# Two of the block's norms move from VectorE to ScalarE in an eight-core attention chain, with reordered queues and an earlier mask load

## The chip, the cores and the metric

One Trainium2 chip, eight cores, all running the same program on their own two sequences of the batch of sixteen. No core talks to another. The metric is the device time of the slowest core in microseconds (us), the median of several executions. The engines of a core are named as in the profile: PE is the matrix engine, PEld its weight load, DVE is VectorE, ACT is ScalarE, POOL is GpSimd, SP issues most DMAs.

## The reference

A chain of four attention layers over `x` (16 x 256 x 256) with a context `ctx` (16 x 120 x 256), all float32. Every core holds two sequences, called slot 0 and slot 1.

```python
x = L0(x, ctx, mask)          # RMS norms, 16 heads of 16, masked softmax, Wo, + x, RMS norm
x = L1(x, ctx, idx)           # each token attends to 3 context rows picked by idx (a gather)
# L2, post-norm block on x:
x = LN(x + SelfAttn(x));      # stage S: causal, 16 heads of 16
x = LN(x + CrossAttn(x,ctx))  # stage C
x = LN(x + FF(x))             # stage F: 256 -> 1024 -> 256, relu
# L3: 16 heads of 64 over ctx, + x, a plain layer norm, output   (stage 3)
```

`LN(y) = (y - m) * rsqrt(v + 1e-5) * g + b`, with mean `m` and variance `v` over the 256 columns of a token. The kernel makes the bare norm `XN = (y - m) * rstd` first. Its transpose goes to PE as input of the next stage, with gain and bias put on by ACT as it empties PSUM (`xT`); the untransposed `XN * g + b` is made by POOL (`residual`) and is added to the output of the next stage.

## The kernel before, in words

The whole chain is cut into steps `name.block.i` (block 0, 1, S, C, F or 3; `i` is a part of it), for each of the two slots. Below, `name.block.i/slot`, with `i` left out where there is one part. Three tables written out by hand, not worked out at run time, set every order: `ORDER` lists the steps of each slot with the PSUM bank of each (there are 8, of 2 KB a partition); `ON` says which engines take part in a step; `TURNS` says for each engine how many steps of slot 0, then of slot 1, and so on, it takes in turn. `merged(engine)` builds the queue of an engine from them. So each engine works through a fixed list of both slots' steps and waits wherever the head of its list isn't ready. A PE step also waits until the engine that reads its bank has emptied what was there before (`room`).

The steps that matter here:

- Start: `cnorm`, `cscale` (norm of the context), `xnorm`, `xscale` (norm of x), `cT`, `xT` (transposes by PE, emptied by ACT), `k`, `q`, `km` (keys masked by head, DVE), `masks` and `marksT` (mask and indices brought into form by DVE and PE), then `S.0` (scores). SP issues the loads in the order context 0, x 0, key and query weights, context 1, x 1, value weights `v0`, mask, indices, further weights. `unread(tile, n)` are n products of the identity with itself that nothing reads; PE does 3 ahead of `cT`, 3 within it, 4 ahead of `xT.0/0` and 3 ahead of `k.0/0`.
- Layer 1: POOL issues the four gathers, and does the small arithmetic of the norms (`outnorm`, `xnorm.1`).
- Stages S and C: scores `S` on PE; `M` (row maxima, DVE); `X` (maxima split in bfloat16 parts, POOL); `NT` (maxima turned, PE and ACT); `ST` (turned scores, PE, then exp by ACT); in S also `Z` (causal zeroing by POOL); `PV` (PE; DVE divides and turns); `OUT` (output product on PE; DVE adds the residual and takes statistics, `bn_stats`).
- The norm after each stage: `ln` is DVE `bn_aggr` (L1015) and `var + eps` (L1017), then POOL `pow` (L595); `scale` is two DVE instructions, one for 128 tokens each (L1022); then `xT` of the next stage on PE (L1118), emptied by ACT with gain and bias (L690); and `residual` on POOL (L600, L603).

Lines of the profile: L1046 unread products; L1102 `cT`; L1118 `xT`; L1040 products of the context; L1060 products of tokens (`q`, `qk`, `qc`, `f1`, `q3`); L1194 scores of block 0; L1215 scores of C; L1268 `NT`; L1285 and L1291 `ST`; L1329, L1331, L1334 `PV`; L1355 `OUT`; L767 and L776 exp of S and C; L813 ACT's half of `xscale`; L609 gather; L581 and L595 small arithmetic on POOL.

Of the kernel before, what the change touches and what calls it, by code (L numbers as in the profile page):

```python
# [27 lines left out]
ALU = mybir.AluOpType  # L28
ACT = mybir.ActivationFunctionType
# [5 lines left out]
P = 128  # L35
CORES = 8
HD = D // H
F = 1024
# [42 lines left out]
def last_tile(p):  # L81
# [50 lines left out]
class Step:  # L132


    def __init__(self, name, block, i, slot):
# [9 lines left out]
        2, 2, 3, 2, 2, 1, 2, 3, 3, 1, 3, 3, 1, 2, 3, 1, 1, 1, 1, 2, 2, 4, 1, 1, 1, 1,  # L145
    ],
    "act": [
        6, 1, 1, 2, 1, 3, 1, 2, 2, 1, 1, 1, 2, 1, 1, 3, 4, 1, 1, 3, 1, 2, 2, 1, 2, 3, 4, 1, 3, 3, 1, 2, 1, 1,
        3, 1, 1, 1, 3, 2, 1, 1, 1, 1, 2, 1, 1, 1, 1, 1, 4, 2, 6, 1, 2, 2, 2, 1, 1, 1, 1, 1, 3, 3, 1, 2, 1, 14,
    ],  # L150
    "dve": [
        4, 1, 2, 3, 2, 1, 2, 2, 1, 1, 1, 1, 3, 1, 1, 1, 1, 1, 2, 1, 1, 4, 2, 1, 3, 1, 1, 2, 1, 2, 1, 1, 4, 1,
        3, 1, 1, 3, 2, 1, 3, 4, 4, 5, 4, 1, 2, 3, 1, 1, 1, 5, 1, 2, 2, 1, 1, 1, 1, 1, 1, 3,
    ],
# [4 lines left out]
    ],  # L159
}  # L160


# [1272 lines left out]
```

## Time and profile before

| | us |
|---|---|
| median of 3 runs | 227.21 (226.83 to 227.97) |
| the profiled execution, its own time | 227.18 |
| its span, slowest of the 8 cores (core 7) | 225.2 |
| the other cores' spans | 221.8 to 224.8 |
| PE busy | 209.1 (93%) |
| DVE busy | 140.0 (62%) |
| ACT busy | 113.6 (50%) |
| POOL busy | 58.1 (26%) |
| granted clock of PE, mean of core 7 | 0.998 of full |

The 2.0 us between the span and the execution's own time lie outside the first and the last instruction of the core. A float32 product shows as two PE instructions of its size. PE's ends are modelled by the profile, so neighbouring rows of PE overlap by up to 0.2 us; where PE waited, the bracket of the row says how long and for whom.

### The profile page before, as it was taken

The page shows a single profiled execution, that of the slowest core. Times are in us where ns is not written, and L with a number is a line of the kernel's source. Part 1 is how long each engine was busy: PE and PEld are TensorE (multiplying, and loading weights), DVE is VectorE, ACT ScalarE, POOL GpSimd, SP SyncE. Part 2 cuts the span into 40 slices and gives each one's busy share as a digit, 9 for nine tenths or more (in the row PEclk, how much of TensorE's full clock was granted, in tenths as well). Part 3 has the DMA queues.
Part 4 walks back from the last instruction along what each step waited for, and adds up shares of the span by engine and source line. Part 5 has one row for each costly group of instructions (what it writes and reads, how often), then busy time and mean ns, then how long its engine had stood idle before and what let it go on. Part 6 is the DMA issues. An engine that isn't in the chain of part 4 may idle for free.

```text
span 225.2 us, 5001 instructions; the slowest of 8 cores (221.8 to 225.2 us)
## 1 busy us (share of the span) xinstructions
PE 209.1 (93%) x1983; PEld 161.3 (72%) x1983; DVE 140.0 (62%) x287; ACT 113.6 (50%) x323; POOL 58.1 (26%) x128
## 2 busy tenths in 40 slices
PE   6899999999999899979879999999999999999991
PEld 5878557679746467657665778868888988788780
DVE  5037576989999897576878873158144833567033
ACT  4765557645231115737237036142279678998700
POOL 3131830822000113536721135223500050000010
PEclk9999999999999999999999999999999999999999
DMA  5999936685014925757005000000000000000001
GB/s 114 270 259 342 346 134 209 198 296 192 18 28 164 226 26 88 101 53 205 3 1 189 0 3 0 3 0 0 4 0 0 3 0 0 3 1 0 3 23 70
DMA packets 26176, 20.13 MB, mean 89 GB/s; under 512 B 20718, under 2 KB 23130, under 8 KB 24874
## 3 DMA queue, kind: packets, MB, share of 16 engines
q1 hardware_dynamic: 25434, 16.67, 27.3%
q0 software_dynamic: 576, 3.15, 4.2%
q8 instruction: 16, 0.26, 0.5%
q14 instruction: 6, 0.05, 0.1%
q10 hardware_dynamic: 144, 0.01, 0.0%
HBM read 16.73 MB, written 3.09 MB: 88 GB/s over the span
## 4 chain that ended last, share of the span: by engine, by line
PE 76%; DVE 14%; issue 3%; ACT 2%; DMA 2%; POOL 1%; POOLq 0%; SPq 0%; DVEq 0%
PE PS L1060 19%; PE PS L1375 11%; PE PS L1040 10%; DVE MX L909 5%; PE PS L1285 5%; PE PS L1355 5%; PE PS L1256 4%; PE PS L1309 3%; PE PS L1300 3%; DVE US L885 3%; PE PS L1118 3%; PE PS L1334 2%; DMA X<-x 2%; PE PS L1215 2%; POOL RSTD L595 1%
## 5 line engine op out<-in xcount | busy, mean ns | idle before, releaser
L909 DVE TENSOR_REDUCE MX<-PS 128x8 f32<-128x960 f32 (+2 forms) x32 | 32.1, 1047 | 12.8 <-PE PS L1199 6.5
L1060 PE MATMUL PS<-XT,W 128*128 128x256 f32 x144 | 33.2, 383 | 0.0
L1060 PEld LDWEIGHTS PS<-XT,W 128*128 128x128 f32 x144 | 26.6, 190 | 4.3 <-issue 0.6
L1375 PE MATMUL PS<-W,WIDE 128*128 128x256 f32 x128 | 28.7, 381 | 0.0
L1375 PEld LDWEIGHTS PS<-W,WIDE 128*128 128x128 f32 x128 | 24.0, 190 | 3.6 <-ACT WIDE L751 0.4
L595 POOL TENSOR_TENSOR RSTD<-VAR,NHALF 128x2 f32<-128x2 f32 (+1 forms) x10 | 6.4, 646 | 76.1 <-DVE VAR L1017 76.1
L784 ACT ACTIVATE US<-PS,NM 128x120 f32<-128x120 f32 x64 | 22.4, 425 | 0.5 <-DVE NM L916 0.4
L1060 PE MATMUL PS<-W,XT 128*128 128x256 f32 (+1 forms) x64 | 19.4, 441 | 0.5 <-ACT XT L695 0.5
L916 DVE TENSOR_REDUCE NM<-PS 128x4 f32<-128x480 f32 x16 | 9.6, 651 | 16.1 <-PE PS L1256 16.1
L1285 PE MATMUL PS<-US 32*120 32x256 f32 (+2 forms) x256 | 16.3, 368 | 1.5 <-ACT MXT L755 0.6
L1040 PE MATMUL PS<-W,CTS 128*120 128x256 f32 (+1 forms) x48 | 17.3, 490 | 0.0
L784 ACT ACTIVATION_READ_ACCUMULATOR US<-PS,NM 128x1 f32 x64 | 17.2, 272 | 0.0
L1355 PE MATMUL PS<-W,XT 128*128 128x256 f32 x64 | 15.7, 385 | 0.9 <-ACT PT L767 0.5
L767 ACT ACTIVATE PT<-PS 128x1024 f32<-128x1024 f32 (+1 forms) x16 | 12.0, 812 | 7.5 <-PE PS L1291 7.4
L1060 PEld LDWEIGHTS PS<-W,XT 128*128 128x128 f32 x64 | 11.5, 190 | 5.7 <-issue 4.0
L617 POOL CAST MXB<-MX 128x16 bf16<-128x16 f32 x12 | 2.7, 228 | 49.0 <-DVE MX L909 48.9
L1355 PEld LDWEIGHTS PS<-W,XT 128*128 128x128 f32 x64 | 11.8, 190 | 4.3 <-issue 1.6
L1285 PEld LDWEIGHTS PS<-US 32*120 32x120 f32 (+1 forms) x256 | 10.9, 181 | 4.8 <-issue 2.4
L776 ACT ACTIVATE PT<-PS 120x1024 f32<-120x1024 f32 x8 | 7.8, 1023 | 10.9 <-PE PS L1291 10.9
L690 ACT ACTIVATE XT<-PS,SHAPE 128x256 f32<-128x256 f32 x12 | 6.1, 563 | 13.8 <-PE PS L1118 13.6
L885 DVE STREAM_TRANSPOSE US<-PS 128x512 f32<-128x512 f32 x12 | 11.6, 1028 | 1.7 <-PE PS L1060 1.7
L630 POOL TENSOR_SCALAR_AFFINE_SELECT PT<-PT 128x512 f32<-128x512 f32 x16 | 10.1, 646 | 9.6 <-ACT PT L767 9.5
(165 smaller groups left out, 385.4 us busy)
## 6 DMA issues: line engine op xcount, KB each, us to landing
W<-wall SPq DMA_DIRECT2D x9, 1024.0 KB, 7.6
scratch<-WIDE SPq DMA_DIRECT2D x6, 240.0 KB, 3.6
ROW<-rows SPq DMA_DIRECT2D x1, 1024.0 KB, 11.6
X<-x SPq DMA_DIRECT2D x2, 256.0 KB, 6.0
W<-wall SPq DMA_DIRECT2D x1, 512.0 KB, 7.9
W<-wall SPq DMA_DIRECT2D x2, 256.0 KB, 9.0
scratch<-WIDE SPq DMA_DIRECT2D x2, 256.0 KB, 2.7
VS<-scratch SPq DMA_DIRECT2D x4, 128.0 KB, 5.4
```

Of the source, the lines that this page charges most:

```text
L630: gp.affine_select(out=diagonal, in_=diagonal, compare_op=ALU.is_ge, fill=0.0, base=0, pattern=[[0, 4], [1, P]], channel_multiplier=-1).th ...
L767: act.activation(dst.rearrange("p (a m) t n -> p a m (t n)", a=2), b[:, :, 0:2 * n].rearrange("p a (m n) -> p a m n", m=2), ACT.Exp, scale ...
L784: ins = act.activation(probs(s, i)[:, own], PS[:, x.banks[i % 2], own], ACT.Exp, bias=NM[s][:, i, h:h + 1], accum_out=SUM[s][:, i // 2, 0, ...
L885: ins = dve.transpose(tile[s][:, i, :, :].rearrange("p m (a b) -> p b m a", b=HD), src[:, :, None, :].to_broadcast([P, HD, 2, HD]))
L909: dve.tensor_reduce(dst, src, AX.X, ALU.max, negate=True).then_inc(d_empty[s], 1)
L916: dve.tensor_reduce(NM[s][:, 2 * i + e, :], tiles[e], AX.X, ALU.max, negate=True).then_inc(top_ready[s], 1)
L1040: ins = pe.matmul(out, lhs[k], rhs[k], start=(k == 0), stop=(k == len(lhs) - 1))
L1060: ins = pe.matmul(out, lhs[k], rhs[k], start=(k == 0), stop=(k == 1))
L1256: ins = pe.matmul(PS[:, st.banks[e], j * C:(j + 1) * C], WIDE[s][rows, m * T + qt * P:m * T + (qt + 1) * P], K3T[s][rows, p, j, :], start= ...
L1285: pe.matmul(tiles[j][0:n, m * w:(m + 1) * w], keys, queries, start=(m == 0), stop=False, skip_group_check=True)
L1355: ins = pe.matmul(PS[:, st.banks[t], 0:D], XT[s][:, k, t * P:(t + 1) * P], WO[blk][:, k, :], start=(k == 0), stop=(k == 1))
L1375: ins = pe.matmul(b[:, 0:D], WIDE[s][:, k * T + i * P:k * T + (i + 1) * P], w[:, k, :], start=(k == 0), stop=(k == 7))
```

## The change

1. `scale.S` and `scale.C` (both slots) go from DVE to ACT. ACT computes `Identity(rstd * X + shift)`, two instructions of 128 x 256. For it DVE makes `NMEAN = -mean` (one instruction more in `ln`), and POOL, behind its `pow`, waits for its own result and makes `SHIFT = NMEAN * RSTD`. `scale.F` and `scale.3` stay on DVE. PE's `xT.C`, `xT.F` and POOL's `residual` wait for ACT's semaphore `norm_ready` in place of `x_ready`.
2. SP issues mask and indices ahead of context 1, x 1 and `v0`.
3. Unread products: 3 ahead of `cT`, 5 within it, 1 ahead of `xT.0/0`, 4 ahead of `k.0/0`: 13 as before.
4. `ORDER`, `TURNS` and the banks are written anew. (Steps named `H` in the new text belong to no engine.)

```diff
+        NMEAN, SHIFT = two("NMEAN", [P, 2]), two("SHIFT", [P, 2])
...
-            load_slot(1)
-            load("v0", "v0")
             sp.wait_ge(marks_cleared, 1)
             sp.dma_start(MROW[0:P:32, :], mask...).then_inc(marks_loaded, 16)
             sp.dma_start(IDX[:, :], idx...).then_inc(idx_loaded, 16)
+            load_slot(1)
+            load("v0", "v0")
...
                     gp.tensor_tensor(RSTD[s][:, part], VAR[s][:, part], NHALF[:, part], ALU.pow).then_inc(rstd_ready[s], 1)
+                    if blk in "SC":
+                        gp.wait_ge(rstd_ready[s], 2 + LN_NO[blk])
+                        gp.tensor_tensor(SHIFT[s][:, :], NMEAN[s][:, :], RSTD[s][:, part], ALU.mult).then_inc(shift_ready[s], 1)
...
+                if st.name == "scale" and blk in "SC":
+                    act.wait_ge(rstd_ready[s], 2 + LN_NO[blk])
+                    act.wait_ge(shift_ready[s], LN_NO[blk])
+                    for t in range(2):
+                        act.activation(XN[s][:, t, :], X[s][:, t, :], ACT.Identity, scale=RSTD[s][:, t:t + 1],
+                                       bias=SHIFT[s][:, t:t + 1]).then_inc(norm_ready[s], 1)
...
+                    if blk in "SC":
+                        dve.tensor_scalar(NMEAN[s][:, :], MV[s][:, :, 0], -1.0, None, ALU.mult)
                     dve.tensor_scalar(VAR[s][:, part], MV[s][:, part, 1], EPS_OF[4], None, ALU.add).then_inc(moments[s], 1)
-                if st.name == "scale":
+                if st.name == "scale" and blk in "F3":
...
-                    unread(bank(st)[:, 0:P], 3)
+                    unread(bank(st)[:, 0:P], 4)
...
-                                unread(b[:, 3 * P:4 * P], 3)
+                                unread(b[:, 3 * P:4 * P], 5)
...
-                        unread(PS[:, st.banks[0], 0:P], 4)
+                        unread(PS[:, st.banks[0], 0:P], 1)
```

What the new tables change in the queues, where the prediction speaks of it:

| engine | before | after |
|---|---|---|
| PE, start | k/0, q/0, marksT, cT/1, S.0.0/0 | k/0, marksT, q/0, cT/1, S.0.0/0 |
| DVE, start | xscale/0, km/0, masks, marksT | xscale/0, masks, marksT, vpad/1, km/0 |
| ACT, start | cT/0, xT/0, cnorm/1, k/0 | cT/0, cnorm/1, xT/0, k/0 |
| POOL, layer 1 | gather.1.0/1, outnorm/0, xnorm.1/0 | outnorm/0, gather.1.0/1, xnorm.1/0 |
| SP | load.Q3, load.F2, cin/1 | cin/1, load.Q3, load.F2 |
| PE, S to C | OUT.S/0, ckT/0, NT.S.1/1, ST.S.2/1, PV.S.0/1, xT.C/0, ST.S.3/1, qc/0 | OUT.S/0, NT.S.1/1, ST.S.2/1, ckT/0, PV.S.0/1, xT.C/0, ST.S.3/1, qc/0 |
| PE, further on | OUT.S/1, NT.C.1/0, ckT/1, ST.C.1/0, PV.C.0/0, xT.C/1, PV.C.1/0, qc.0/1, OUT.C/0, k3.1/1, S.C.0/1, xT.F/0, qc.1/1, f1.0/0 | OUT.S/1, NT.C.1/0, ST.C.1/0, PV.C.0/0, PV.C.1/0, xT.C/1, OUT.C/0, qc.0/1, ckT/1, k3.1/1, qc.1/1, xT.F/0, S.C.0/1, f1.0/0 |
| ACT | ckT/0, NT.S.1/1, ST.S.2/1, xT.C/0, ST.S.3/1 | NT.S.1/1, ST.S.2/1, scale.S/0, ckT/0, xT.C/0, ST.S.3/1 |
| ACT, further on | ST.C.1/0, xT.C/1, xT.F/0 | ST.C.1/0, scale.S/1, xT.C/1, ckT/1, scale.C/0, xT.F/0 |
| DVE | ln.S/1, scale.S/1, PV.C.0/0, PV.C.1/0, qc.0/1, OUT.C/0, ln.C/0, scale.C/0, k3.1/1, M.C.0/1 | ln.S/1, PV.C.0/0, PV.C.1/0, OUT.C/0, ln.C/0, qc.0/1, k3.1/1, qc.1/1, M.C.0/1 |
| POOL | ln.S/0, Z.S.2/1, Z.S.3/1, residual.S/0 | ln.S/0, residual.S/0, Z.S.2/1, Z.S.3/1 |

The bank of `ckT/0` becomes 3 (it was 6), and `ST.S.3/1` takes banks 0 to 3. From `f1.0/0` on, PE's queue holds the same steps in nearly the same order.

## Rows read from the trace of the kernel before

**Rows 1.** The page: its span, and busy time and instructions of each engine.
```profile
span 225.2 us, 5001 instructions; the slowest of 8 cores (221.8 to 225.2 us)
PE 209.1 (93%) x1983; PEld 161.3 (72%) x1983; DVE 140.0 (62%) x287; ACT 113.6 (50%) x323; POOL 58.1 (26%) x128
```
**Rows 2.** Busy time by stretch: length, PE, PEld, DVE, ACT, POOL, clock, DMA share, GB/s.
```profile
0.00:10.00 10.00, 6.71 (x30) 6.32 (x31) 3.61 (x15) 5.28 (x16) 3.02 (x19) 1.00 0.71 167
...
65.00:100.00 35.00, 31.87 (x520) 21.39 (x518) 29.28 (x42) 10.67 (x20) 8.25 (x24) 1.00 0.55 107
100.00:131.00 31.00, 27.70 (x374) 20.76 (x366) 23.52 (x53) 14.21 (x23) 11.38 (x21) 1.00 0.27 76
131.00:220.00 89.00, 88.43 (x650) 73.54 (x648) 41.44 (x95) 53.43 (x189) 18.07 (x24) 1.00 0.01 3
```
**Rows 3.** The page's chain that ended last, by engine.
```profile
PE 76%; DVE 14%; issue 3%; ACT 2%; DMA 2%; POOL 1%; POOLq 0%; SPq 0%; DVEq 0%
```
**Rows 4.** Timeline of PE, start: start, duration, line, operation, count.
```profile
7.15 1.93 PE L1046 MATMUL PS<-ID 128*128 128x128 f32 x8
8.87 1.06 PE L1118 MATMUL PS<-ID,XN 128*128 128x128 f32 x4
...
11.01 1.83 PE L1040 MATMUL PS<-CTS,W 128*128 128x120 f32 x8
...
15.40 1.09 PE L1194 MATMUL PS<-US 32*128 32x240 f32 x16
```
**Rows 5.** Timeline, ACT's half of xscale; the two context loads, issues (ns, us) and landings.
```profile
7.33 0.51 ACT L813 ACTIVATE XN<-X,RSTD 128x256 f32<-128x256 f32 x1 [0.69 <-POOL RSTD L547]
```
```profile
L429 SPq DMA_DIRECT2D CX<-ctx x2: 466/482/497, 0.8 to 2.3; - x2
...
DMA to landing us min/median/max: 2.2/5.0/7.8
```
**Rows 6.** Timeline of POOL, layer 1: the gather that is moved.
```profile
41.89 0.93 POOL L609 DMA_INDIRECT US<-scratch,ROW  x1 [0.27 <-issue]
```
**Rows 7.** Timeline of PE, stages S and C; bracket: idle before, releaser.
```profile
105.96 0.66 PE L1118 MATMUL PS<-ID,XN 128*128 128x128 f32 x4
...
109.67 1.17 PE L1215 MATMUL PS<-US 32*128 32x120 f32 x32 [0.33 <-issue]
...
113.23 1.17 PE L1215 MATMUL PS<-US 32*128 32x120 f32 x32 [0.92 <-DVE MX L909]
...
115.18 1.14 PE L1285 MATMUL PS<-US 32*120 32x256 f32 x16 [0.57 <-ACT MXT L755]
...
121.55 0.67 PE L1118 MATMUL PS<-ID,XN 128*128 128x128 f32 x4 [0.27 <-DVE XN L1022]
...
125.46 1.13 PE L1355 MATMUL PS<-W,XT 128*128 128x256 f32 x4 [0.17 <-DVE XT L971]
...
129.73 0.67 PE L1118 MATMUL PS<-ID,XN 128*128 128x128 f32 x4 [0.42 <-DVE XN L1022]
...
131.10 1.10 PE L1060 MATMUL PS<-XT,W 128*128 128x256 f32 x4
```
**Rows 8.** ACT: the exp ahead of the first norm (timeline); the group of L690.
```profile
104.58 1.94 ACT L767 ACTIVATE PT<-PS 128x1024 f32<-128x1024 f32 x2 [0.55 <-PE PS L1291]
```
```profile
L690 ACT ACTIVATE XT<-PS,SHAPE 128x256 f32<-128x256 f32 x12 | 6.1, 563 | 13.8 <-PE PS L1118 13.6
```
**Rows 9.** Groups of DVE and POOL by form: the norm's pieces (busy us, mean ns).
```profile
L1022 DVE TENSOR_SCALAR XN<-X,MV,RSTD 128x256 f32<-128x256 f32 x16 | 6.0, 410 | 6.1 <-POOL RSTD L595 6.0
```
```profile
L595 POOL TENSOR_TENSOR RSTD<-VAR,NHALF 128x2 f32<-128x2 f32 x6 | 4.2, 707 | 40.7 <-DVE VAR L1017 40.7
...
L581 POOL TENSOR_TENSOR SS<-VAR,EPS 128x2 f32<-128x2 f32 x2 | 0.4, 194 | 0.2
```
**Rows 10.** Timeline of POOL: the first half of residual.S/0, and DVE's scale.S/0.
```profile
105.27 0.73 DVE L1022 TENSOR_SCALAR XN<-X,MV,RSTD 128x256 f32<-128x256 f32 x2 [0.83 <-POOL RSTD L595]
```
```profile
109.38 1.27 POOL L600 TENSOR_TENSOR X<-XN,ROW 128x512 f32<-128x512 f32 x1
```

More of the change, by code:

```diff
@@ L144 @@
     "gp": [
-        2, 2, 3, 2, 2, 1, 2, 3, 3, 1, 3, 3, 1, 2, 3, 1, 1, 1, 1, 2, 2, 4, 1, 1, 1, 1,
+        2, 2, 3, 2, 3, 1, 1, 3, 4, 1, 2, 3, 2, 2, 2, 1, 1, 2, 1, 1, 1, 1, 1, 2, 1, 1, 1, 2,
     ],
     "act": [
-        6, 1, 1, 2, 1, 3, 1, 2, 2, 1, 1, 1, 2, 1, 1, 3, 4, 1, 1, 3, 1, 2, 2, 1, 2, 3, 4, 1, 3, 3, 1, 2, 1, 1,
-        3, 1, 1, 1, 3, 2, 1, 1, 1, 1, 2, 1, 1, 1, 1, 1, 4, 2, 6, 1, 2, 2, 2, 1, 1, 1, 1, 1, 3, 3, 1, 2, 1, 14,
[3 rows of a table added]
     ],
     "dve": [
-        4, 1, 2, 3, 2, 1, 2, 2, 1, 1, 1, 1, 3, 1, 1, 1, 1, 1, 2, 1, 1, 4, 2, 1, 3, 1, 1, 2, 1, 2, 1, 1, 4, 1,
-        3, 1, 1, 3, 2, 1, 3, 4, 4, 5, 4, 1, 2, 3, 1, 1, 1, 5, 1, 2, 2, 1, 1, 1, 1, 1, 1, 3,
+        3, 1, 1, 1, 1, 1, 1, 2, 4, 2, 1, 1, 1, 1, 3, 1, 1, 1, 1, 2, 3, 4, 2, 1, 3, 1, 1, 2, 1, 2, 1, 1, 3, 1,
+        4, 1, 1, 2, 1, 1, 3, 4, 1, 1, 4, 4, 3, 1, 2, 1, 1, 3, 1, 1, 1, 5, 1, 1, 1, 1, 1, 1, 2, 1, 1, 4,
     ],
     "pe": [
[3 rows of a table removed]
[3 rows of a table added]
     ],
@@ L361, in build @@
         moments = sem2("moments")
-        x_ready = sem2("x_ready")
+        x_ready, norm_ready, shift_ready = sem2("x_ready"), sem2("norm_ready"), sem2("shift_ready")
         residual_ready = sem2("residual_ready")
@@ L515, in _ @@
                 if st.name == "store":
-                    sp.wait_ge(x_ready[s], 8 + i)
+                    sp.wait_ge(x_ready[s], 4 + i)
                     sp.dma_start(out[s, i * P:(i + 1) * P, :], XN[s][:, i, :]).then_inc(stored[s], 16)
@@ L595, in _ @@
                     gp.tensor_tensor(RSTD[s][:, part], VAR[s][:, part], NHALF[:, part], ALU.pow).then_inc(rstd_ready[s], 1)
+                    if blk in "SC":
+                        gp.wait_ge(rstd_ready[s], 2 + LN_NO[blk])
+                        gp.tensor_tensor(SHIFT[s][:, :], NMEAN[s][:, :], RSTD[s][:, part], ALU.mult).then_inc(shift_ready[s], 1)
                 if st.name == "residual":
                     gain, shift = {"S": ("g1", "b1"), "C": ("g2", "b2"), "F": ("g3", "b3")}[blk]
-                    gp.wait_ge(x_ready[s], 1 + 2 * LN_NO[blk])
+                    if blk == "F":
+                        gp.wait_ge(x_ready[s], 3)
+                    else:
+                        gp.wait_ge(norm_ready[s], 2 * LN_NO[blk])
                     gp.tensor_tensor(X[s][:, :, :], XN[s][:, :, :], rows_of(gain), ALU.mult).then_inc(var_ready, 1)
@@ L1115, in _ @@
                         else:
-                            pe.wait_ge(x_ready[s], {"C": 2, "F": 4, "3": 6}[blk] + t)
+                            pe.wait_ge((x_ready if blk == "3" else norm_ready)[s], {"C": 1, "F": 3, "3": 2}[blk] + t)
                         for k in range(2):
```

67 rows, old and new, of tables (ON, ORDER, TURNS) are left out of this document.

## The prediction, made before the changed kernel was run

> **What bounds the kernel now.** I read the page's busy times first: PE works 209.1 of 225.2 us, DVE 140.0, ACT 113.6 [rows 1]. The chain that ended last says the same in another way: 76% of it is PE, 14% DVE, and ACT has 2% [rows 3]. Then the busy time by stretch, which shows where PE's 16 idle us lie: 3.3 in the first 10 us, 3.1 between 65 and 100, 3.3 between 100 and 131, and 0.6 in the 89 us from 131 to 220 [rows 2]. Most of the rest lies behind 220, in the last norm and the store. So from 131 us on PE's queue is full. Whatever happens earlier reaches the end only as the time at which PE begins `f1.0/0`, 131.10 us [rows 7]; the work behind it is the same after the change. The granted clock is 1.00 in all four stretches, the full 2.4 GHz. The question is what the change does to the start, to the gather stage and to the stretch 100 to 131, where the moved norms lie. The 0.42 and 0.27 us for which PE waits there on DVE's XN [rows 7] are all that the norms cost it directly.
>
> **Start.** PE does 8 instructions of unread products, 7.15 to 9.08, and only then turns x, although the second half of x is ready at 7.84 (7.33 + 0.51) [rows 4, 5]. With one product (two instructions, at 1.93 / 8 = 0.24 each) PE is free at about 7.8 and starts `xT` at 7.9. The turning takes about 0.86 (1.06 less the usual overlap), then come 4 unread products, 1.7 to 1.9 for 8 instructions, so `k/0` starts at 10.5 to 10.7 in place of 11.01. Then 1.65 for `k`, 0.3 for `marksT`, 1.75 for `q` and 0.55 for `cT/1` give 14.75 to 15.0 for `S.0.0/0`, against 15.40 [rows 4]. The queues around it: the two unread products added within `cT` fall in a time when PE waits for the normed context anyway. ACT takes `cnorm/1` ahead of `xT/0`, and context 1 lands 7.8 us after its issue at 2.3, at 10.1 [rows 5]. So ACT empties `xT/0` from 10.7 to 11.6, before `q` wants it at 12.4. DVE has `masks`, `marksT` and the clearing of a tile (`vpad/1`) ahead of `km/0` and by my count ends that level with PE. That leaves a gain of 0.4 to 0.7; I take 0.6. Bounds: 0 if context 1 or the mask lands more than 1 us later in the new SP order; 1.0 if PE gets all of the 1 us that is taken away ahead of `xT`. Afterwards PE, then the gather's chain, carry the gain on, as both begin in PE's queue.
>
> **Layer 1.** POOL issues `gather.1.0/1` between `outnorm/0` and `xnorm.1/0`. The instruction is 0.93 us [rows 6], and used to sit ahead of a wait that it filled; now the `pow` of slot 0 ends about 0.75 us later, `outscale/0` with it, and DVE reaches `OUT.0/1` and then the first gather product about 0.3 us later. DVE's timeline shows no wait in the products behind it, so I charge +0.3; bounds 0 (DVE finds it again) and 0.75 (all of it). `cin/1` goes ahead of two weight loads on SP; the weights are wanted 60 us later and the values' round trip stands behind the same steps as before, so 0. Stretch 65 to 100 has the same order on PE and DVE, other banks with the same readers: 0.
>
> **The norms.** Price first. Before: POOL's `pow` 0.71, then two DVE instructions, 0.73 together, starting right behind it [rows 9, 10]. After: DVE one small instruction more (0.08 from start to start), `pow` 0.71, `mult` 0.19 and 0.08 to start it [rows 9], then ACT. The trace has no Identity from SBUF with two scalars. Its nearest rows are L690, the same function with both scalars from PSUM, 0.56 each, 12 of them in 6.1 busy us, so 1.02 a pair [rows 8], and L813 from SBUF with one scalar, 0.51 [rows 5]. I take 1.02 for the pair; bounds 0.73, DVE's pair, and 1.13, two of 0.56 without overlap. So a norm is 0.08 + 0.27 + 0.29 = 0.64 us longer in a row where ACT is free, and DVE is rid of 0.73 us of work and 0.8 of waiting four times.
>
> The cost table of the Trainium skill (VectorE: DVE Perf Modes, on the TRN2 errata) gives a ScalarE instruction from SBUF 224 cycles and one per element at 1.2 GHz, an estimate of 0.40 us here and 0.80 a pair. The trace's 0.51 [rows 5] is above it, and the sum by the table would be 0.2 us less at each place where ACT's pair is on the path.
>
> Now the walk, in the time of the profile before.
> - `scale.S/0` sits behind the exp of `ST.S.2/1`. That starts earlier, at 104.1 (`ckT` is out of its way, 104.58 before), takes 1.94 and ends at 106.04 [rows 8]. The shift is ready at 105.6, so ACT's queue decides. ACT ends the pair at 107.06; DVE ended it at 106.0 [rows 10]. PE turned x from 105.96 without a wait [rows 7]. Now it idles 0.55 before the first half and 0.15 before the second. ACT then empties `ckT/0` (0.57), whose bank `ST.S.3/1` needs: 0.3 more.
> - `qc/0`, its DVE part and `S.C.0/0` come 0.85 late (0.15 idle). `residual.S/0` is now ahead of `Z.S.2/1` and `Z.S.3/1` on POOL. It starts at 107.1, lasts twice 1.27 [rows 10], and the Zs follow until 112.2, so PE waits 0.6 for them at `PV.S.1/1`; then 0.25 for DVE's maxima at `S.C.1/0` and 0.57 for `NT` as before [rows 7].
> - At `PV.C.0/0` the relief of DVE shows. It has no `scale.S/1` and takes the heads at once. `OUT.C/0` gets its second half at 126.0, against 125.46 [rows 7], so 0.3 of 0.85 are won back. But `xT.C/1` no longer stands between `PV.C.0/0` and `PV.C.1/0`, and PE has nothing to do during the exp of `ST.C.1/0`: 1.0 idle; then 0.45 at `OUT.C/0` and 0.1 at `xT.F/0`, where `qc`, `ckT` and `k3` cover ACT's slower norm.
>
> Idle after: 0.55 + 0.15 + 0.3 + 0.15 + 0.6 + 0.25 + 0.57 + 1.0 + 0.45 + 0.1 = 4.1. Before, six waits: 0.33 + 0.92 + 0.57 + 0.27 + 0.17 + 0.42 = 2.7 [rows 7]. So +1.4. Bounds: -2.7, if the relief of DVE closes all six; +2.6, if each of four norms also shows its 0.64 less what the cover takes, and the waits for Z double. `scale.C/1` has three `q3` products as cover, 5.2 us: 0. If that cover were gone it would cost 0.64. Behind 131 us PE's queue stays full; ACT's exps of stage 3 lie earlier than they did.
>
> **Sum.** -0.6 + 0.3 + 1.4 = +1.1, on the profiled execution's 227.18 (span 225.2 and 2.0 outside it, the median of the runs within 0.03): 228.3 us.
>
> **The rivals.**
> - Faster: DVE was the limit in 100 to 131. It is busy 23.5 of 31 us there [rows 2], and each norm also makes it wait 0.8 behind POOL; 1.5 us come off its list four times. If PE then waits only 1.3 of the 2.7, and the start gives 0.6, the time is 227.2 - 0.6 - 1.4 = 225.2, or 225.9 if layer 1 and half a wait take 0.7 back. I put the case at 225.7. For it: DVE stands in the chain with 14% [rows 3]. Against it: PE's largest wait, 0.92, is for maxima of slot 0, which come ahead of the second norm. It decides if `xT.C/0` starts before 106.3.
> - Slower by more: ACT's queue is the new wait. `scale` is behind an exp each time; if the first norm is 1.5 us late and not 1.06, and POOL's detour delays `PV.S.1/1` by 1.2, the stretch costs 2.2, and with 0.3 in layer 1 and nothing at the start the sum is 229.7. The Trainium skill (ScalarE: Activation LUTs, Rules for kernel authors) puts multiplies and adds on VectorE; what that would do here is this case.
> - Nothing: start and stretch cancel, or PE's idle time only changes place: 227.2.
>
> **How the numbers follow.** A change under about 0.5% (1.1 us) can't be told from none here. The forecast's case, 227.3 to 229.2, gets 0.45; slower by more 0.20; faster 0.20; nothing 0.15. The forecast lies on the edge of 0.5%, so its case gives 0.25 to "within" and 0.20 to "slower". Faster 0.20; within 0.25 + 0.15 = 0.40; slower 0.20 + 0.20 = 0.40. The range that holds 8 in 10 cuts the outer part of both outer cases: 225.6 to 229.9.
>
> **What would show it.** In the new profile `xT.0/0` on PE at 7.9 and `S.0.0/0` at 14.8; the second `pow` of layer 1 about 0.75 later relative to the gathers; L813's like at 0.5 us for ACT's new line; PE's `xT.C/0` with a wait of about 0.5 for ACT; POOL's residual ahead of the Zs and a PE wait at `PV.S.1/1`; a PE wait of 1.0 for an exp between the two `PV.C` of slot 0; `f1.0/0` at 131.1 + 1.1 = 132.2. It is wrong if PE's idle time in that stretch falls below 3 us, or if the waits in 65 to 100 change, which I hold equal.

## The result and the profile after

The changed kernel takes 229.65 us in the median of 10 runs (228.99 to 230.5), the kernel before 227.34 beside it (226.67 to 228.67). The ratio is 1.0097, with a 95% interval of 1.0073 to 1.0121: slower by 1.0%, 2.3 us. The forecast was 228.3, with the sign right and half the size. The time of a run, here and below, is the median of all its executions; ratios, intervals and means over cores leave out the executions in which the cores of one die ran slow. The profiled execution took 229.19 us, with a span of 227.2 on its slowest core.

The page after: its span and the busy time of each engine, which answer to [rows 1], and the chain that ended last, which answers to [rows 3].

```profile
span 227.2 us, 5014 instructions; the slowest of 8 cores (224.0 to 227.2 us)
...
PE 209.2 (92%) x1983; PEld 160.7 (71%) x1983; DVE 139.9 (62%) x283; ACT 117.7 (52%) x331; POOL 59.1 (26%) x132
...
PE 66%; DVE 19%; ACT 5%; issue 5%; POOL 2%; DMA 2%; POOLq 0%; SPq 0%; DVEq 0%; ACTq 0%
```

PE does the same work, 209.2 us against 209.1; the span is 2.0 longer. So all of it is waiting, and the chain shows for whom: PE's share falls from 76 to 66%, DVE's rises from 14 to 19, ACT's from 2 to 5. The stretches (length, then busy PE, PEld, DVE, ACT and POOL, granted clock, DMA share, GB/s), which answer to [rows 2]:

```profile
0.00:10.00 10.00, 6.48 (x33) 6.08 (x34) 4.21 (x18) 5.51 (x18) 3.05 (x19) 0.93 0.73 170
10.00:65.00 55.00, 53.91 (x423) 38.81 (x423) 39.55 (x77) 30.10 (x78) 16.79 (x39) 0.98 0.64 213
65.00:100.00 35.00, 31.52 (x505) 21.08 (x506) 29.29 (x42) 10.12 (x19) 8.11 (x24) 1.00 0.58 112
100.00:131.00 31.00, 26.45 (x350) 19.82 (x342) 22.53 (x49) 16.38 (x26) 12.27 (x25) 1.00 0.23 71
131.00:220.00 89.00, 88.56 (x677) 73.33 (x676) 41.27 (x91) 55.63 (x194) 17.16 (x23) 1.00 0.00 1
```

PE idles 4.55 us between 100 and 131, where it idled 3.30. The first 10 us have a granted clock of 0.93 on this core; we come back to that.

The start of PE, which answers to [rows 4]:

```profile
7.17 0.39 PE L1063 MATMUL PS<-ID 128*128 128x128 f32 x2
8.10 0.74 PE L1135 MATMUL PS<-ID,XN 128*128 128x128 f32 x4 [0.54 <-ACT XN L828]
8.63 1.92 PE L1063 MATMUL PS<-ID 128*128 128x128 f32 x8
10.35 1.82 PE L1057 MATMUL PS<-CTS,W 128*128 128x120 f32 x8
...
14.78 1.09 PE L1211 MATMUL PS<-US 32*128 32x240 f32 x16
```

`xT.0/0` comes 0.77 sooner and `S.0.0/0` at 14.78 in place of 15.40, as forecast. The stretch with the norms, which answers to [rows 7] (bracket: idle before, releaser):

```profile
107.05 0.83 PE L1135 MATMUL PS<-ID,XN 128*128 128x128 f32 x4 [0.56 <-ACT XN L823]
...
111.10 1.17 PE L1232 MATMUL PS<-US 32*128 32x120 f32 x32 [0.34 <-issue]
112.55 0.66 PE L1346 MATMUL PS<-PT,VS 128*32 128x256 f32 x8 [0.28 <-POOL PT L638]
...
114.66 1.17 PE L1232 MATMUL PS<-US 32*128 32x120 f32 x32 [0.56 <-DVE MX L924]
...
116.56 1.14 PE L1302 MATMUL PS<-US 32*120 32x256 f32 x16 [0.52 <-issue]
...
123.31 1.07 PE L1351 MATMUL PS<-PT,VA 120*32 120x256 f32 x16 [1.02 <-ACT PT L784]
...
126.45 1.13 PE L1372 MATMUL PS<-W,XT 128*128 128x256 f32 x4 [0.61 <-DVE XT L986]
...
133.17 1.13 PE L1077 MATMUL PS<-XT,W 128*128 128x256 f32 x4
```

`f1.0/0` begins at 133.17, 2.07 later than in [rows 7], and from there to the end both kernels need the same: 225.16 - 131.10 = 94.06 and 227.24 - 133.17 = 94.07.

**Every core tells it.** One profile has eight cores, which run the same program on data that land at different times. Most distances between the same two instructions are nearly equal on all of them, so they measure far more finely than the run times. The table gives, in us (a range over the cores, or their median), the distances from the start to `S.0.0/0`, on to DVE's first gather product (`GK.1.0/0`), to PE's `OUT.S/0`, `xT.C/0`, `S.C.0/0`, `OUT.C/0`, `xT.F/0` (all of slot 0) and to the end.

```
                 0>S.0   S.0>GK        GK>OUT.S  >xT.C/0  >S.C  >OUT.C  >xT.F  >end   OUT.S>end
before (8 cores) 12.1-15.4  31.53-32.25  53.80     5.22     3.71  14.59   5.46   95.42   124.40
after  (8 cores) 12.0-14.8  31.82-32.45  53.81     5.99     4.05  13.70   6.50   95.94   126.17
```

The last column is the distance from `OUT.S/0` to the end: on core 1 of after 227.24 - 101.06 = 126.18, on core 7 of before 225.16 - 100.74 = 124.42 [rows 1, 7]. It grows by 1.77 us, and on every core by 1.7 to 1.9. The stretch before it is equal to 0.01. The shortest distance from `S.0` to the first product grows from 31.53 to 31.82, by 0.29. The first column scatters by up to 3.3 us from core to core and the second by 0.7, the others by about 0.2 or less in these two profiles. With the first goes the slowest core, which is what the run times show.

### The profile page after: what moved, and what is told of

Its sections match the earlier page's. It is cut to its first block, busy times and chain, and to the rows that moved or that the text cites. A ratio compares the mean times of both kernels' runs of the same rounds, so it can differ in the third digit from the quotient of the medians.

```text
span 227.2 us, 5014 instructions; the slowest of 8 cores (224.0 to 227.2 us)
## 1 busy us (share of the span) xinstructions
PE 209.2 (92%) x1983; PEld 160.7 (71%) x1983; DVE 139.9 (62%) x283; ACT 117.7 (52%) x331; POOL 59.1 (26%) x132
## 4 chain that ended last, share of the span: by engine, by line
PE 66%; DVE 19%; ACT 5%; issue 5%; POOL 2%; DMA 2%; POOLq 0%; SPq 0%; DVEq 0%; ACTq 0%
PE PS L1077 17%; PE PS L1392 11%; PE PS L1302 5%; DVE MX L924 5%; PE PS L1057 4%; PE PS L1372 4%; PE PS L1273 3%; PE PS L1326 3%; PE PS L1317 3%; PE PS L1135 3%; DVE US L900 2%; PE PS L1351 2%; PE PS L1232 2%; DMA X<-x 2%; DVE W1S L939 2%
## 5 line engine op out<-in xcount | busy, mean ns | idle before, releaser
L792 ACT ACTIVATION_READ_ACCUMULATOR US<-PS,NM 128x1 f32 x64 | 15.8, 248 | 0.0
L759 ACT ACTIVATE WIDE<-PS 128x512 f32<-128x512 f32 x16 | 9.4, 606 | 4.3 <-PE PS L1077 2.8
## 6 DMA issues: line engine op xcount, KB each, us to landing
ROW<-rows SPq DMA_DIRECT2D x1, 1024.0 KB, 11.6
```

Source lines behind the costliest of these rows:

```text
L759: act.activation(WIDE[s][:, i * 512:(i + 1) * 512], bank(st), ACT.Copy, scale=0.125 if st.name == "q3" else 1.0).then_inc(a_empty[s], 1)
L792: ins = act.activation(probs(s, i)[:, own], PS[:, x.banks[i % 2], own], ACT.Exp, bias=NM[s][:, i, h:h + 1], accum_out=SUM[s][:, i // 2, 0, ...
```

## The experiments

All are timed against the kernel before in 5 rounds. "Distance" is the last column of the table.

**One gather back.** The interleaving numbers of POOL's queue:

```diff
-        2, 2, 3, 2, 3, 1, 1, 3, 4, 1, 2, 3,
+        2, 2, 3, 2, 2, 1, 2, 3, 4, 1, 2, 3,
```

> The changed kernel with one gather of slot 1 back ahead of slot 0's norm on POOL, nothing else. If the gather between the two halves of the norm delays the pow by 1.0 us or more and the first gather product on DVE with it: S.0.0/0 to the first gather product is 0.3 shorter on every core (31.5 in place of 31.8), 0.9 on a slow one, and the time is 0.3 to 0.9 below the changed kernel's 229.65, 228.8 to 229.4. Rival (DVE is limited by the products ahead of it, not by the norm): no difference, 229.6.

Measured: 228.96 us, ratio 1.0065 (1.0039 to 1.0091). POOL on core 0 of the changed kernel, then on core 0 of this one (timeline):

```profile
39.78 0.19 POOL L583 TENSOR_TENSOR SS<-VAR,EPS 128x2 f32<-128x2 f32 x1
40.49 0.96 POOL L617 DMA_INDIRECT US<-scratch,ROW  x1 [0.52 <-POOL SS L583]
41.47 0.21 POOL L589 TENSOR_TENSOR VAR<-SS 128x2 f32<-128x2 f32 x1
41.76 1.04 POOL L592 TENSOR_TENSOR RSTD<-VAR,NHALF 128x4 f32<-128x4 f32 x1
```

```profile
39.41 0.94 POOL L617 DMA_INDIRECT US<-scratch,ROW  x1 [0.30 <-issue]
...
40.66 0.20 POOL L583 TENSOR_TENSOR SS<-VAR,EPS 128x2 f32<-128x2 f32 x1
41.12 0.20 POOL L589 TENSOR_TENSOR VAR<-SS 128x2 f32<-128x2 f32 x1 [0.26 <-ACT WIDE L815]
41.39 1.04 POOL L592 TENSOR_TENSOR RSTD<-VAR,NHALF 128x4 f32<-128x4 f32 x1
```

Counted from `S.0.0/0` (12.21 and 12.91 us) the `pow` ends at 30.59 and at 29.52, 1.07 sooner; the first gather product follows at 31.83 and 31.51. So a gather in the middle of the norm delays it by 1.07, and DVE, which has other work meanwhile, loses 0.3 of that. `S.0` to the first product is 31.50 to 32.15 here. The larger values occur with and without the edit, so the 0.9 that the expectation allows for a slow core is not this wait. The 0.3 rests on the distances: the intervals of the two ratios overlap.

**The residual back.** The interleaving numbers of POOL's queue again, further on:

```diff
-        ..., 4, 1, 2, 3, 2, 2, 2, 1, ...
+        ..., 4, 1, 2, 3, 1, 2, 3, 1, ...
```

> The changed kernel with POOL's residual.S of slot 0 back behind the two last masking steps (Z.S.2, Z.S.3) of slot 1, nothing else. Theory P (DVE's product OTN took 1.41 us in place of 0.42 because POOL's residual product ran beside it, and that delays qc and everything behind it): OTN is 0.4 us again, S.C.0/0 comes 0.8 to 1.0 us sooner after xT.C/0, PV.S.1/1 waits no longer for Z, and the time is 228.4 to 228.9 against 229.65. Rival Q (ACT's late norm sets the pace, and the residual only slows another DVE instruction further on): OTN is 0.4 but the time stays within 0.3 of 229.65.

Measured: 229.34 us, ratio 1.0109 (1.0065 to 1.0153), distance 126.1 to 126.2 on seven cores: nothing. On core 5 it is 127.74, all of it between `S.C.0/0` and `OUT.C/0` (15.29 in place of 13.70), where the granted clock fell; that fall comes back below. DVE in the changed kernel, with POOL's product beside it, and then DVE in this one (timelines):

```profile
107.61 1.41 DVE L984 TENSOR_TENSOR OTN<-OT,REC 128x256 f32<-128x256 f32 x1
109.05 0.45 DVE L986 STREAM_TRANSPOSE XT<-OTN 128x256 f32<-128x256 f32 x1
109.93 1.95 DVE L900 STREAM_TRANSPOSE US<-PS 128x512 f32<-128x512 f32 x2 [0.43 <-PE PS L1077]
```

```profile
107.47 1.27 POOL L608 TENSOR_TENSOR X<-XN,ROW 128x512 f32<-128x512 f32 x1 [1.59 <-ACT XN L823]
```

```profile
107.48 0.42 DVE L984 TENSOR_TENSOR OTN<-OT,REC 128x256 f32<-128x256 f32 x1
107.94 0.45 DVE L986 STREAM_TRANSPOSE XT<-OTN 128x256 f32<-128x256 f32 x1
109.80 1.93 DVE L900 STREAM_TRANSPOSE US<-PS 128x512 f32<-128x512 f32 x2 [1.42 <-PE PS L1077]
```

DVE's product of two tensors in SBUF begins 0.14 after POOL's, ends 0.28 after it (POOL's ends at 108.74), and takes 1.41 in place of 0.42. The Trainium skill (SBUF — State Buffer, "SBUF: two separate sides") says that a VectorE instruction with two SBUF inputs and a GpSimd instruction that reads SBUF exclude each other for the whole instruction; the trace agrees. Yet the microsecond costs nothing: DVE then waits for PE's `qc` anyway, 0.43 in the one kernel and 1.42 in the other. The same holds for PE's wait of 0.28 for the masking steps: it is gone, and `S.C.1/0` waits 0.92 for the maxima in place of 0.56. `S.C.0/0` comes 4.04 after `xT.C/0` here and 4.05 in the changed kernel. Theory P falls; Q holds.

**The square: engine against order.** In the changed kernel's order, the norms back on DVE:

```diff
-                    for t in range(2):
-                        act.activation(XN[s][:, t, :], X[s][:, t, :], ACT.Identity, scale=RSTD[s][:, t:t + 1],
-                                       bias=SHIFT[s][:, t:t + 1]).then_inc(norm_ready[s], 1)
...
-                if st.name == "scale" and blk in "F3":
+                if st.name == "scale":
```

> The changed kernel, its order, loads and unread products, but the first two norms of X back on DVE (two scaling instructions right behind the statistics, as in the kernel before), with no shift on POOL and no scale on ACT. On every core the distance from OUT.S/0 to the end is 124.4 us in the kernel before and 126.15 in the changed one. Theory A (the norm's place on ACT is the cost: two instructions at 0.54 behind an exp, and emptying ckT and xT pushed behind them): the distance falls to 124.6 to 125.2 and the time by 1.0 to 1.5 below the changed kernel's 229.65. Rival D (the new order is the cost: no xT.C of slot 1 between the two PV.C, ckT, S.C and ST.C moved): the distance stays at 125.8 or more.

And in the old order, the norms on ACT: the kernel before with these steps in ACT's queue, and the norm of stage C likewise ahead of `xT.F`.

```diff
-ST.S.2/1 xT.C.0/0
+ST.S.2/1 scale.S.0/0 xT.C.0/0
...
-ST.C.1/0 xT.C.0/1
+ST.C.1/0 scale.S.0/1 xT.C.0/1
```

> The other corner of the same square: the kernel before with its old order, loads and unread products, and only the engine changed: the first two norms on ACT with the shift on POOL, each put on ACT right ahead of emptying the turned X that it makes. Theory A: the distance from OUT.S/0 to the end grows from 124.4 by 0.9 to 1.7, to 125.3 to 126.1, and the time to 228.3 to 229.0. Rival D: it grows by 0.5 or less. If it grows by more than the whole 1.75, the new order in fact repaired part of what the move costs.

Measured: 232.82 us, ratio 1.0226 (1.0188 to 1.0263), and 233.57, ratio 1.0256 (1.0228 to 1.0285). The distances, shortest of the eight cores:

```
                norms on DVE   norms on ACT
old order          124.4          128.5
new order          127.9          126.1
```

The shortest is shown because it is a core whose granted clock held. With norms on DVE in the new order only two cores stay near it (127.9 and 128.1); on the other six the clock falls at about 132 to 135 us and the distance is 129.5 to 129.7. In the old order with norms on ACT it falls on three of eight, which have 129.7 to 131.4.

Theory A falls in both runs. The number of D, 125.8 or more, is met in the first, but the distance did not stay, it grew; in the second D falls. What came is the third case named for the second run: the new order repaired part of what the move costs. Neither the engine nor the order is "the cost"; each alone costs more than the two together. In the old order the move costs 4.1, and PE's three turned X show where (timeline, core 0 of the old order with norms on ACT):

```profile
105.99 0.84 PE L1135 MATMUL PS<-ID,XN 128*128 128x128 f32 x4 [1.12 <-ACT XN L823]
...
123.05 0.83 PE L1135 MATMUL PS<-ID,XN 128*128 128x128 f32 x4 [1.59 <-ACT XN L823]
...
131.81 0.84 PE L1135 MATMUL PS<-ID,XN 128*128 128x128 f32 x4 [1.01 <-ACT XN L823]
```

The three waits add up to 3.72, against 0 + 0.27 + 0.42 in [rows 7]. In the new order the first of the three is 0.56, and at the other two PE waits for nothing longer than 0.2. The new order in turn does not suit norms on DVE, at least in the one place tried, right behind the statistics: there `xT.F/0` waits twice for them and `S.C.0/1` for the transposes behind them (timeline, core 1):

```profile
129.43 0.41 PE L1119 MATMUL PS<-ID,XN 128*128 128x128 f32 x2 [0.31 <-DVE XN L1023]
130.68 0.44 PE L1119 MATMUL PS<-ID,XN 128*128 128x128 f32 x2 [0.84 <-DVE XN L1023]
131.73 1.17 PE L1216 MATMUL PS<-US 32*128 32x120 f32 x32 [0.61 <-DVE US L886]
```

The step from `OUT.S/0` to `xT.C/0` compares the engines within the new order: 5.37 on DVE, 5.99 on ACT, so 0.62 at the first norm. Every later step but the one to `S.C` is shorter on ACT, by 0.3, by 0.4 and from `xT.F/0` to the end by 1.7, or by 3.3 on the cores whose clock fell.

**The turned X back between the two `PV.C`.** In PE's queue:

```diff
-... PV.C.0/0 PV.C.1/0 xT.C.0/1 OUT.C.0/0 ...
+... PV.C.0/0 xT.C.0/1 PV.C.1/0 OUT.C.0/0 ...
```

> The changed kernel with PE's turning of slot 1's X (xT.C/1) put back between the two PV.C of slot 0, where PE now waits 1.0 us for an exp; nothing else moved. If that wait is a loss of its own, it shrinks to 0.4 and the distance from OUT.S/0 to the end falls by 0.4 to 0.6, the time to 229.1 to 229.3. Rival (the exp of ST.C.1/0 and DVE behind it set OUT.C/0 anyway): the wait only moves to OUT.C/0 and the distance stays within 0.1 of 126.15.

Measured: 231.29 us, ratio 1.0162 (1.013 to 1.0194), distance 127.5 to 128.5. That is 1.35 to 2.4 worse than the changed kernel, and not better by 0.5. On the three cores whose clock held in this stretch it is 1.35: 0.85 up to `OUT.C/0` and 0.5 from there to `xT.F/0`. PE's wait (timeline, core 5):

```profile
123.95 0.83 PE L1135 MATMUL PS<-ID,XN 128*128 128x128 f32 x4 [1.59 <-ACT XN L823]
124.72 1.82 PE L1351 MATMUL PS<-PT,VA 120*32 120x256 f32 x16
```

The X turned there waits for ACT's norm, which stands behind the very exp that `PV.C.1/0` wants. The wait of 1.02 that it was to fill becomes 1.59. The new order had taken `xT.C/1` out of there for that reason; the 1.0 us of idle time is the cheaper of the two. On this core the 16 products behind the wait take 1.82 in place of 1.07, as the granted clock has fallen.

**The start by itself**, on the kernel before, with the new order up to 40 us:

```diff
-            load_slot(1)
-            load("v0", "v0")
             sp.wait_ge(marks_cleared, 1)
...
+            load_slot(1)
+            load("v0", "v0")
             sp.dma_start(ROWS8[:, :], rows).then_inc(rows8_in, 16)
...
-                                unread(b[:, 3 * P:4 * P], 3)
+                                unread(b[:, 3 * P:4 * P], 5)
...
-                        unread(PS[:, st.banks[0], 0:P], 4)
+                        unread(PS[:, st.banks[0], 0:P], 1)
```

> The kernel before with only the new start: mask and indices loaded early, unread products 4/5/1 and the new order until the first norm behind attention 0 (about 40 us), everything from there on as before, same banks at the joint. In profiles the median core has S.0.0/0 at 13.64 before and 12.76 after the change. If the start is worth that on the slowest core too: the distances behind it are as before (53.8 from the first gather product to OUT.S/0, 124.4 from there to the end) and the time is 226.3 to 226.8 against 227.3. Rival (the slowest core is the one whose context lands last, or whose clock falls to its half in the first 15 us; the order of the loads does not help it): within 0.3 of before.

Measured: 229.16 us, ratio 1.0062 (1.004 to 1.0085): slower. The distances behind the start are those of before on six of eight cores; the mean over all cores and runs is 224.59 us against 224.45 beside it, but the slowest core is 1.5 later (227.17 against 225.70 on average). The start does not lose on the mean; it scatters. Two things are seen in the profile. First, `S.0.0/0` comes at 12.3 to 15.9, against 12.1 to 15.4. Second, on core 0 the granted clock falls once more, long after the start (stretches, columns as above):

```profile
110.00:115.00 5.00, 3.79 (x97) 3.13 (x98) 4.52 (x7) 0.00 (x0) 3.38 (x7) 1.00 0.01 3
115.00:120.00 5.00, 4.43 (x35) 3.51 (x33) 2.63 (x4) 2.29 (x3) 0.82 (x4) 0.66 0.02 5
```

There PE had idled 0.33, 0.92 and 0.56 us in the stretch before, as on all cores of this kernel and of the one before. On this core alone it fell to its lower level, and the step from `S.C` to `OUT.C` took 16.23 in place of 14.59.

The clocks of all the executions say how much this weighs. A core counts as fallen here when its mean granted clock is 0.992 or less. In the new start alone that is so for 22 of the 56 cores of seven executions, in the kernel before beside it for 6 of 64. The cores that are not fallen span 223.76 us on the mean, against 224.36 in the kernel before: 0.6 less, the gain that was forecast. The 22 fallen ones span 225.86, and in six of the seven executions the slowest core is one of them. So the gain is there, and it is lost on the cores whose clock falls. These means don't say where in the kernel a core fell.

**The unread products by themselves**, 4/5/1 in the kernel before:

```diff
-                    unread(bank(st)[:, 0:P], 3)
+                    unread(bank(st)[:, 0:P], 4)
...
-                                unread(b[:, 3 * P:4 * P], 3)
+                                unread(b[:, 3 * P:4 * P], 5)
...
-                        unread(PS[:, st.banks[0], 0:P], 4)
+                        unread(PS[:, st.banks[0], 0:P], 1)
```

> The kernel before with the unread products 4/5/1 in place of 3/3/4 and nothing else (old loads, old order, norms on DVE). From ACT's scaling of x to S.0.0/0 the eight cores of three profiles with the old start take 6.95 us on average, those of seven with the new start 6.52. Theory S (all of that 0.4 comes from the products): 6.5 on average here too, time 0.2 to 0.5 below before on the mean core. Rival (it needs the moved marksT and cnorm too, and without the products ahead of xT more cores fall to TensorE's lower level at the start): no gain on the mean core, slowest core 0 to 1 later, as in the run with the whole new start.

Measured: 228.22 us, ratio 1.0013 (0.998 to 1.0047), 6.50 us from the scaling of x to `S.0.0/0`. So the products alone give the same mean as all the kernels with 4/5/1, and the new order adds nothing that can be seen. The eight cores lie between 5.6 and 7.2, so the 0.4 itself is known only roughly, and the time does not show it.

**More unread products before the context**, in the kernel before (8 in place of 3), in the new start alone, and in the changed kernel with its gather back (8 in place of 5):

```diff
-                                unread(b[:, 3 * P:4 * P], 5)
+                                unread(b[:, 3 * P:4 * P], 8)
```

> The kernel before with 8 unread products in place of 3 while PE waits for the normed context, nothing else. Theory W: as above, scaling of x to S.0.0/0 5.7 to 6.2 on most cores in place of 6.95 on average, time 0.5 to 1.0 below before, which would beat both kernels. Rival: 6.9 and no change.

> The earlier run with the new start alone (norms on DVE, old order from 40 us), with 8 unread products in place of 5 while PE waits for the normed context. In the profiles a core whose PE worked through from 1.6 to about 5.3 with the context early steps up from 0.21 to 0.11 us from matmul to matmul at about 4.7 and reaches S.0.0/0 5.6 us after the scaling of x; one that idled 0.6 to 1.7 us before its context stays at 0.21 until 10 or 12 us and needs 6.7 to 8.1. Theory W (the idle time in front of the context keeps PE at the low level, and products in it cure that): 5.6 to 6.0 on at least six of eight cores, slowest core 1.0 to 1.5 earlier than with the new start alone: 226.0 to 227.0 us. Rival (the step up has another cause, or the products only push xT back): the mean stays above 6.4 and the time within 0.3 of the run with the new start alone.

> The changed kernel with the gather of slot 1 back ahead of slot 0's norm on POOL, and 8 unread products in place of 5 in front of the context. Theory W: its start gains as above, its late half keeps the 126.15 us from OUT.S/0 to the end: 0.8 to 1.2 us below the run with the gather alone (228.96), 227.8 to 228.2, no better than before. Rival: 228.9.

```
                              scaling of x to S.0.0/0   S.0.0/0        ratio to before
                               mean    longest          latest core
old start    (3 profiles)      6.95    8.07             15.8
4/5/1        (8 profiles)      6.52    7.92             15.9
3/8/4        (before_busy)     5.97    6.57             13.6           0.9983 (0.995  to 1.0017)
4/8/1        (start_busy)      6.07    6.60             13.6           0.9975 (0.9951 to 0.9999)
4/8/1        (gather_busy)     5.88    6.51             13.9           1.0023 (1.0002 to 1.0045)
```

Theory W holds for the start: 17 of 24 cores need 6.2 or less, and no core more than 6.6; but in the new start alone four of eight cores need 6.0 or less, where at least six were expected. In time it gave less than expected: 227.31 us where 226.0 to 227.0 stood, 227.49 and 228.39 in the other two. The mean span falls by only 0.4 (8 products in the kernel before) and 0.5 (in the new start alone) against the kernel before beside them, where the start gained 0.9 to 1.0. The profiles show one place where some is lost again: from the first gather product to `OUT.S/0` five of the 24 cores need 54.1 to 55.4 us in place of 53.8, and on the longest of them PE waits 1.9 us for the reread values (`VS<-scratch`). And cores still fall to the lower level: 14 of 72 and 19 of 88 have a mean granted clock of 0.992 or less, and 27 of 184 in the kernel before beside them. A core with 8 products (core 2 of the first of them), and then core 2 of the changed kernel, timelines of PE:

```profile
3.50 3.00 PE L1046 MATMUL PS<-ID 128*128 128x128 f32 x16
6.34 0.37 PE L1102 MATMUL PS<-ID,CN 120*128 120x120 f32 x2
6.55 1.06 PE L1046 MATMUL PS<-ID 128*128 128x128 f32 x8
...
8.55 1.09 PE L1040 MATMUL PS<-CTS,W 128*128 128x120 f32 x8
```

```profile
6.57 0.66 PE L1119 MATMUL PS<-ID,CN 120*128 120x120 f32 x2 [0.43 <-ACT CN L668]
...
8.68 1.91 PE L1063 MATMUL PS<-ID 128*128 128x128 f32 x8
10.39 1.63 PE L1057 MATMUL PS<-CTS,W 128*128 128x120 f32 x8
```

Eight unread instructions take 1.06 us in the one and 1.91 in the other: from start to start (6.55 to 7.45, and 8.68 to 10.39) 0.11 or 0.21 us each, the two levels of 2.4 and 1.2 GHz. In the first, PE worked without a pause until the context came, and by the starts of its instructions it stepped up at about 5.7. In the second it waited in front of the context and stayed low until about 11.6. The Trainium skill (TensorE: Matmul & The Clock Gate, on the HAM clock gate) gives an idle array 1.2 GHz and one kept busy 2.4; the trace agrees. The granted clock of that stretch reads 1.00 on core 2 of the changed kernel all the same. It was below 1 on core 1 only, where a wait of 1.36 us stands in front of the context: that core had stepped up and fell again (0.50 from 9 to 11 us). So at the start the time of one matmul tells the level, and a reading of 1.00 does not.

**The two halves apart.** These two ran before those above. The queues are spliced at 65 us: the new order up to there with the old behind it, and the reverse.

> The kernel before with only the early half of the change: mask and indices loaded early, unread products regrouped 4/5/1, the new order of the first 65 us, but slot 1's first gather kept ahead of slot 0's norm on POOL; the norms of X stay on DVE and everything from 65 us on has the old order. Theory A (the new start is worth what the profile of after showed at the first S, -0.6, and the late half is where the time is lost): 226.4 to 226.8 us against 227.3 before, S.0.0/0 some 0.6 to 0.9 earlier on the median core, and the distance from OUT.S/0 to the end 124.4 as before. Rival B (the slowest core is the one whose context lands last, and it gains nothing from the new order): within 0.3 of before. Rival C (the extra loss lies in the early half): slower than before by 0.3 or more.

> The other half: the kernel before up to 65 us (old loads, old unread products, old POOL order), then the new order with the first two norms of X on ACT and the shift on POOL. Theory A: all of the loss and 1.8 of it: the distance from OUT.S/0 to the end is 126.2 in place of 124.4 on every core, and the time 229.1 us. Rival C (half or more of the loss is in the early half): the distance grows by under 1.1 and the time is 228.4 or less.

Measured: 231.4 us, ratio 1.013 (1.0076 to 1.0185), and 237.79, ratio 1.0429 (1.0374 to 1.0483). As times they say nothing on the halves. At the joint the PSUM banks no longer fitted: `S.S.0/0` wanted the banks of the step right before it and waited 0.95 us for them, and from the first gather product to `OUT.S/0` the cores took 54.6 to 59.2 and 56.6 to 63.0 us, in place of 53.8; on two and three of the cores the granted clock fell there too. On every core the distance behind that was 124.4 with the old order and 126.1 to 126.3 with the new one, so what was asked of them is in their profiles.

## Why the prediction was right in sign and half the size

**Full queue behind 131.** Right: 94.06 and 94.07 us from `f1.0/0` to the end.

**Layer 1, +0.3.** Right, and for the reason given: +0.29 from `S.0.0/0` to the first product, and 0.3 back with the gather. The second `pow` is 1.07 late and not 0.75, so DVE hides more of it than was thought.

**Start, -0.6.** The step that failed. The two rows forecast came out (7.9 against 8.10, 14.8 against 14.78), but they are rows of the slowest core of each profile, where TensorE was at its lower level and each product taken away counts double: 8 unread instructions take 1.93 us in [rows 4] and 1.92 after. The prediction read the granted clock of 1.00 as full speed there, and its own row of 1.93 shows that it was not. From the scaling of x to `S.0.0/0` the gain is 0.43 on the mean of all cores, and 0.6 in span on the cores whose clock held. But the time is the slowest core's: there it is nothing that can be measured with the products alone, and with the whole new start the time is 1.4 us longer than before, and more cores fall to the lower level (22 of 56, against 6 of 64). Why they do is open; no run took the loads or the order by themselves. The prediction looked at one core and never asked what makes it the slowest.

**The norms, +1.4.** Right in mechanism, with +1.77 measured. Term by term, forecast and measured idle time:

```
xT.C/0 for ACT                 0.55    0.56
its second half                0.15    0.17
ST.S.3/1 / S.C.0/0           0.3 + 0.15   0.12 + 0.34
PV.S.1/1 for the Zs            0.6     0.28
S.C.1/0 for the maxima         0.25    0.56
ST.C.0/0                       0.57    0.52
between the two PV.C           1.0     1.02
OUT.C/0                        0.45    0.61
xT.F/0, both halves            0.1     0.3
sum                            4.1     4.5       (before 2.7)
```

`PV.S.1/1` and `S.C.1/0` must be read together, 0.85 and 0.84: what PE does not wait for the one it waits for the other, as the experiment with the residual shows. The measured 0.17, 0.12 and 0.3 have no bracket; they are how much longer PE's rows or the steps between them are. The terms that were mis-sized are `OUT.C/0`, by 0.16, and `xT.F/0`, by 0.2, where `qc`, `ckT` and `k3` did not cover the norm in full. The path between them was also not as forecast: `S.C.0/0` comes 1.1 later behind `OUT.S/0` and not 0.85, and 0.44 of it is won back by the second half of `OUT.C/0`, not 0.3. ACT's pair is 1.08 and not 1.02. ACT's pair after (timeline):

```profile
104.48 1.94 ACT L775 ACTIVATE PT<-PS 128x1024 f32<-128x1024 f32 x2 [0.90 <-PE PS L1308]
106.31 1.08 ACT L823 ACTIVATE XN<-X,SHIFT,RSTD 128x256 f32<-128x256 f32 x2
107.29 0.56 ACT L716 ACTIVATE US<-PS 128x480 f32<-128x480 f32 x1
```

The estimate of 0.80 for the pair by the Trainium skill (VectorE: DVE Perf Modes) was 0.28 too low.

**65 to 100 equal.** Right to 0.01 us.

**The rivals.** "Faster" fell at its own test, `xT.C/0` at 107.05 and not before 106.3. That DVE limits the stretch is not shown; of its premise this much is true, that within the new order ACT is the better place. "Slower by more" named 229.7 us, which is the time measured; its mechanism is not what happened, as the first norm is 1.1 late and not 1.5, and `PV.S.1/1` 0.28 and not 1.2. (Its stretch, too, adds up to 1.4 + 0.44 + 0.6 = 2.4 and not 2.2.) The forecast's own case ended at 229.2: the measured time lies above it, and within the stated range only by the part kept for this rival. The mean core goes roughly with the forecast's terms as measured, -0.43 + 0.29 + 1.77 = +1.6: the mean over cores and executions is 225.43 us, and that of the kernel before is 223.86, 224.09 or 224.45 in three other sets, so it rose by 1.0 to 1.6. The rest of the 2.3 is scatter between the cores: the slowest lies 2.1 above the mean, and 1.3 to 1.7 before. Falls of the clock are part of it. In the changed kernel 9 of 96 cores have a mean granted clock of 0.992 or less and span 227.2 us against 225.2 for the others, and in six of twelve executions the slowest core is one of them. No spans by core exist for the kernel before in the same set, and in the other three its share of such cores goes from 1 of 112 to 27 of 184, so how much of the 2.3 they cost stays open.

**Versions that beat both.** The new start with 8 products, norms on DVE and the old order behind 40 us, is at 0.9975 of before (0.9951 to 0.9999), 1.2% under the changed kernel. The gain over before is small, and its interval ends just under 1. The same products on the kernel before alone shorten the start by as much, but their ratio can't be told from 1.

## What to carry to other kernels

Moving work to a freer engine and reordering around it are one change: here, on cores whose clock held, either alone costs 3.5 to 4.1 us and both together 1.8, so price the move in the order that it will have, and look at which instruction of the new engine's queue stands ahead of it. A kernel's time is its slowest core's: read a step that is to gain at the start on all cores, as distances between two instructions, before its gain goes into a sum, and look at the granted clock of every core of every execution, as one that falls can cost more than the step gains. A long wait of DVE or POOL, or one slowed to three times its length, is worth nothing until you have seen who waits behind it.

## What the runs showed of the hardware

In one and the same kernel TensorE ran its start at full rate on some cores and at half on others: around a pause before the context of 0.49 us (core 0 of the changed kernel) and 0.43 (core 2) the matmuls took 0.11 us each on the first and 0.21 on the second. Core 0 had stepped up ahead of its pause: the ten unread instructions in front of it took 1.94 us, and 2.35 on core 2. Between the scaling of x and `S.0.0/0` the cores of the two kernels needed 5.6 to 8.1 us. Five more unread products, which compute nothing, gave back 1.0 us of it on the mean of the cores (6.95 to 5.97). After waits of 0.33, 0.92 and 0.56 us one behind the other the granted clock fell later too, on one core and not on its neighbours with the same waits, and the step took 1.6 us longer there; with the same waits but for the last, 0.52, it fell on one of eight cores again (15.29 in place of 13.70 us). A DVE product of two SBUF tensors took 1.41 us beside a POOL product, and 0.42 alone.
